# Three quarters of x loaded ahead of the last attention, into the place of weights that are no longer read

### Which function is being tuned?

```python
def reference(x, ctx_4096, pos_BxS2, mask_BxSxS2_ik0, g_xattn, g_ffn, ...):
    x = x + jnp.tanh(g_xattn[0]) * _L0_xattn_ref(_layernorm(x, axis=-1), ctx_4096, ...)
    x = x + jnp.tanh(g_ffn[0]) * _L0_ffn_ref(_layernorm(x, axis=-1), ...)
    x = x + jnp.tanh(g_xattn[1]) * _L1_xattn_ref(_layernorm(x, axis=-1), ctx_4096, ...)
    x = x + jnp.tanh(g_ffn[1]) * _L1_ffn_ref(_layernorm(x, axis=-1), ...)
    x = x + jnp.tanh(g_xattn[2]) * _L2_xattn_ref(_layernorm(x, axis=-1), ctx_4096, ...)
    x = x + jnp.tanh(g_ffn[2]) * _L2_ffn_ref(_layernorm(x, axis=-1), ...)
    x = x + jnp.tanh(g_xattn[3]) * _L3_xattn_ref(_layernorm(x, axis=-1), ctx_4096, ctx_4096,
                                                 pos_BxS2, mask_BxSxS2_ik0, ...)
    x = x + jnp.tanh(g_ffn[3]) * _L3_ffn_ref(_layernorm(x, axis=-1), ...)
    return x

def _L3_xattn_ref(query, key, value, position_ids, src_mask, Wq, Wk, Wv, Wo):   # 32 heads of 128, 8 key heads
    q = (query @ Wq).reshape(nb, q_len, H, D).transpose(0, 2, 1, 3)
    ...
    q = q * cos + _rotate_half(q) * sin
    k = k * cos + _rotate_half(k) * sin
    ...
    scores = jnp.einsum('bhqd,bhkd->bhqk', q, k) / jnp.sqrt(jnp.float32(D))
    scores = jnp.where(mask == 0, jnp.float32(-1000000000.0), scores)
    attn = jax.nn.softmax(scores, axis=-1)
    x = jnp.einsum('bhqk,bhkd->bhqd', attn, v)
    return x @ Wo
```

### What was edited?

X, its raw statistics and its means and variances get their places at the start of the program. X lies over the memory of the weights M, W0 and W1 of the first layers. Once these have been read for the last time, in the last turn, SyncE loads the three quarters of x that the earlier turns have stored. In that turn VectorE also takes the statistics of the first two quarters, between the input scaling of the third feed-forward layer and the products with its signs. The second stage loads only the last quarter, behind the first Wq, keys and values. TensorE begins that stage with 24 products of 512 columns into a bank of PSUM from which nobody reads them. A scratch tile of the first stage shrinks from five parts to three.

```diff
--- before.py
+++ after.py
@@ -531,7 +531,7 @@
             turned = sb("weights", [P, WIN, TP], stack=mine)
             qk1 = sb("products1", [P, TC, TP // 2, WIN], stack=mine)
             mx1, sum1 = sb("mx1", [P, TP], stack=mine), sb("sum1", [P, TP], stack=mine)
-            rec1, spare = sb("rec1", [P, TP], stack=mine), sb("spare", [P, 5 * TP], stack=mine)
+            rec1, spare = sb("rec1", [P, TP], stack=mine), sb("spare", [P, 3 * TP], stack=mine)
             vR = sb("vR", [P, 2, CH, SHIFTED], stack=mine)
             pR = sb("pR", [P, 2, 2, D], stack=mine)
             qs, oS = sb("qs", [P, 2, D], stack=mine), sb("oS", [P, D], stack=mine)
@@ -604,6 +604,8 @@
         route2_ready, comb2_cleared = signal("route2_ready", 1), signal("comb2_cleared", 1)
         y2_high, y2_split = signal("y2_high", 4), signal("y2_split", 4)
         x_done = signal("x_done", 4)
+        x_ahead = [new_semaphore(nc, w, f"early_x_ahead{t}") for t in range(TURNS - 1)]
+        counted = new_semaphore(nc, w, "early_counted")
         pos_in, hot_ready = signal("pos_in", 1, 16), signal("hot_ready", 1)
         table_in, row_ready = signal("table_in", 1, 16), new_semaphore(nc, w, "early_row_ready")
         rope_kept, minus_kept = signal("rope_kept", 1, 16), signal("minus_kept", 1, 16)
@@ -784,6 +786,12 @@
                 store(turn)
             attention1(TURNS - 1)
             load_positions(TURNS - 1)
+            banks.wait_filled(sp, TURNS - 1, "base", 1, QUAD - 1)
+            sp.wait_ge(stored.sem, (TURNS - 1) * QUAD * 16 + 1)
+            for t in range(TURNS - 1):
+                sp.dma_start(w["X"][:, t * QUAD:(t + 1) * QUAD, :],
+                             io["x_mid"][t * D:(t + 1) * D, :].rearrange("(t p) n -> p t n", p=P))\
+                  .then_inc(x_ahead[t], 16)
             store(TURNS - 1)
             rope_kept.wait(sp, TURNS - 1, 0)
             minus_kept.wait(sp, TURNS - 1, 0)
@@ -1853,6 +1861,14 @@
                 if more:
                     body(turn + 1, True, "lows", (2, 3))
                     body(turn + 1, True, "projected")
+                if not more:
+                    for t in range(TURNS - 1):
+                        dve.wait_ge(x_ahead[t], 16)
+                    for i in range(2 * QUAD):
+                        dve.bn_stats(w["xstats"][:, i, :], w["X"][:, i, :]).then_inc(counted, 1)
+                    for i in range(2 * QUAD):
+                        dve.wait_ge(counted, i + 1)
+                        dve.bn_aggr(w["xmv"][:, i, :], w["xstats"][:, i, :]).then_inc(counted, 1)
                 for j in range(QUAD):
                     banks.wait_filled(dve, turn, "sign2", j)
                     banks.drain(dve.tensor_tensor(osb[:, j, :], banks.bank("sign2", j), osb[:, j, :], ALU.mult),
@@ -1960,11 +1976,11 @@
         hs, hsT = sb("hs", [P, 2, LORA3]), sb("hsT", [LORA3, 2, P])
 
         mask_raw = sb("mask_raw", [P, TILES, SEQ], I32)
-        xstats, xmv = sb("xstats", [P, TILES, 6]), sb("xmv", [P, TILES, 2])
+        xstats, xmv = w["xstats"], w["xmv"]
         xvare, xrstd, xoffset = sb("xvare", [P, TILES]), sb("xrstd", [P, TILES]), sb("xoffset", [P, TILES])
 
         banks = Banks(nc, ctx, w, "la", plan, before, ends)
-        x_loaded = [signal(f"x_loaded{t}", 0, 16) for t in range(TURNS)]
+        x_loaded = signal("x_loaded", 0, 16)
         rope_loaded = [signal(f"rope_loaded{t}", 0, 16) for t in range(TURNS)]
         mask_loaded, first_q_loaded = signal("mask_loaded", 0, 16), signal("first_q_loaded", 0, 16)
         mean_step, root_step = signal("mean_step", 0), signal("root_step", 0)
@@ -2036,10 +2052,13 @@
         def quad(t):
             return slice(t * QUAD, (t + 1) * QUAD)
 
+        def means(t):
+            return t + 1 if t < 2 else 9 * (t - 1) + 2
+
         @block.sync
         def _(sp):
             def load_x(t):
-                x_loaded[t].send(sp.dma_start(
+                x_loaded.send(sp.dma_start(
                     w["X"][:, quad(t), :], io["x_mid"][t * PER:(t + 1) * PER, :].rearrange("(t p) n -> p t n", p=P)))
 
             def load_rope(t):
@@ -2056,13 +2075,10 @@
                     sp.dma_start(v2[SEQ * half:SEQ * half + SEQ, m, :, :, :].rearrange("p t b n -> p (t b n)"),
                                  io["v3"][bass.ts(at, SEQ), :]).then_inc(v_in[m].sem, 16)
 
-            load_x(0)
             first_q_loaded.send(load_q(sp, io, w, 0))
-            load_x(1)
             load_rope(0)
             load_k(0, 0)
             load_v(0, 0)
-            load_x(2)
             load_x(3)
             mask_loaded.send(sp.dma_start(mask_raw[:, :, :], io["mask"].rearrange("(t p) n -> p t n", p=P)))
             load_rope(1)
@@ -2248,6 +2264,10 @@
                             out_projection(turn, buffer, QUAD - 1, QUAD - 1, "last")
                         add_experts(i - 6)
 
+            unread = w["identh"][:, :].unsqueeze(1).to_broadcast([P, QUAD, P])
+            for _ in range(24):
+                pe.matmul(banks.ps[:, 7, :].rearrange("p (c n) -> p c n", c=QUAD), w["identh"][:, :], unread,
+                          start=True, stop=True)
             turn_first(0)
             for at, (place, which, step) in enumerate(FIRST[:6]):
                 if which is not None:
@@ -2496,7 +2516,7 @@
                     rstd_of(UNITS - 1)
 
             def root_of(t):
-                pool.wait_ge(mean_step.sem, 9 * t + 9)
+                pool.wait_ge(mean_step.sem, means(t))
                 root_step.send(pool.tensor_tensor(xvare[:, quad(t)], xmv[:, quad(t), 1],
                                                 w["eps"][:, :].to_broadcast([P, QUAD]), ALU.add))
                 pool.wait_ge(root_step.sem, 3 * t + 1)
@@ -2681,15 +2701,17 @@
                         final(i - 6)
 
             def first_statistics(t):
-                dve.wait_ge(x_loaded[t].sem, 16)
-                for j in range(QUAD):
-                    i = t * QUAD + j
-                    mean_step.send(dve.bn_stats(xstats[:, i, :], w["X"][:, i, :]))
-                for j in range(QUAD):
-                    i = t * QUAD + j
-                    dve.wait_ge(mean_step.sem, 9 * t + j + 1)
-                    mean_step.send(dve.bn_aggr(xmv[:, i, :], xstats[:, i, :]))
-                dve.wait_ge(mean_step.sem, 9 * t + 8)
+                if t >= 2:
+                    if t == TURNS - 1:
+                        dve.wait_ge(x_loaded.sem, 16)
+                    for j in range(QUAD):
+                        i = t * QUAD + j
+                        mean_step.send(dve.bn_stats(xstats[:, i, :], w["X"][:, i, :]))
+                    for j in range(QUAD):
+                        i = t * QUAD + j
+                        dve.wait_ge(mean_step.sem, means(t) - 9 + j + 1)
+                        mean_step.send(dve.bn_aggr(xmv[:, i, :], xstats[:, i, :]))
+                    dve.wait_ge(mean_step.sem, means(t) - 1)
                 mean_step.send(dve.tensor_scalar(xmv[:, quad(t), 0], xmv[:, quad(t), 0], -1.0, None, ALU.mult))
 
             def first_low(t):
@@ -2720,7 +2742,7 @@
             mean_step.send(dve.tensor_scalar(w["mask"][:, :, :], mask_raw[:, :, :], 0.0, MASKED, ALU.is_equal,
                                              ALU.mult))
             first_low(3)
-            dve.wait_ge(mean_step.sem, 9 * TURNS + 1)
+            dve.wait_ge(mean_step.sem, means(TURNS - 1) + 1)
             softmax(0, Steps(dve, first_step, 2, 0), ("score", "first"), 0, 0, 0)
             first_rotation(5)
             first_rotation(6)
@@ -2744,6 +2766,10 @@
         io["wkv3"] = nc.dram_tensor("wkv3", (KV, P, 4 * C * HD), HALF).ap()
         io["k3"] = nc.dram_tensor("k3", (KV * TURNS * P, QUAD * P), F32).ap()
         io["v3"] = nc.dram_tensor("v3", (KV * TURNS * SEQ, QUAD * 2 * HD), F32).ap()
+        for name, shape in (("xstats", [P, TILES, 6]), ("xmv", [P, TILES, 2])):
+            keep(whole, name, shape)
+        with ExitStack() as over:
+            keep(over, "X", [P, TILES, D])
         with ExitStack() as early:
             for name, cols in (("M", D), ("W0", D), ("W1", D), ("R0", R0 + LORA), ("R1", R1 + LORA), ("Wqd", 64),
                                ("Wkv", P)):
@@ -2761,7 +2787,7 @@
             with stage(nc, w):
                 early_layers(nc, io, w)
         w["prepared"]["stack"].close()
-        keep(whole, "X", [P, TILES, D])
+        keep(whole, "X_place", [P, TILES, D])
         with ExitStack() as attention:
             for name in ("xTh", "xTl"):
                 keep(attention, name, [P, C, TOKENS], HALF)
```

### What does the profiler show before the change?

How to read it: one execution, slowest core, us unless ns; L and a number is a source line. 1 busy time by engine, 2 the same in 40 slices (tenths; PEclk the granted TensorE clock), 3 DMA queues, 4 the chain that set the end, 5 groups by cost and what they waited for, 6 DMA issues and landing times. The chain is left out here.

```text
span 2007.7 us, 37794 instructions
## 1 busy us (share of the span) xinstructions
PE 1828.4 (91%) x14970; PEld 1040.8 (52%) x15120; DVE 1604.0 (80%) x2908; ACT 589.1 (29%) x1371; POOL 717.6 (36%) x810
## 2 busy tenths in 40 slices
PE   8779989999899898998947999999999999999986
PEld 6434565446654466454624555555555555555543
DVE  4678775987679876798738888888888888888895
ACT  2422242223432233322324222222222222222353
POOL 3530242302432114411125434444443434343552
PEclk9889999999999998999978999999999999999998
DMA  8658204472045601464045111021111111111011
GB/s 252 188 160 236 80 10 148 117 199 74 10 153 161 198 26 37 142 180 121 7 128 164 54 48 52 24 74 32 54 53 48 47 50 53 54 33 33 12 43 53
DMA packets 146493, 180.97 MB, mean 90 GB/s; under 512 B 47248, under 2 KB 84784, under 8 KB 146320
## 3 DMA queue, kind: packets, MB, share of 16 engines
q1 hardware_dynamic: 144304, 177.33, 30.2%
q10 hardware_dynamic: 2016, 1.22, 0.3%
HBM read 134.86 MB, written 43.66 MB: 89 GB/s over the span
## 5 line engine op out<-in xcount | busy, mean ns | idle before, releaser
L1426 POOL TENSOR_TENSOR early_vare<-early_mv,w_eps 128x1 f32<-128x1 f32 x96 | 30.9, 322 | 540.5 <-DVE early_mv L1537 531.1
L2450 POOL TENSOR_TENSOR la_q<-la_straight,la_rot 128x512 f32<-128x512 f32 x128 | 163.3, 1275 | 159.4 <-DVE la_rot L2544 159.4
L443 PE MATMUL la_ps<-w_xTl,w_wqh 128*128 128x512 bf16 x512 | 196.1, 383 | 23.5 <-issue 18.3
L444 PE MATMUL la_ps<-w_xTh,w_wql 128*128 128x512 bf16 x511 | 195.4, 382 | 0.0
L443 PE MATMUL la_ps<-w_wol,la_oTh 128*128 128x512 bf16 x512 | 194.0, 379 | 0.3
L444 PE MATMUL la_ps<-w_woh,la_oTl 128*128 128x512 bf16 x512 | 194.0, 379 | 0.0
L442 PE MATMUL la_ps<-w_woh,la_oTh 128*128 128x512 bf16 x506 | 191.8, 379 | 0.9 <-DVE la_oTl L2572 0.9
L2463 POOL TENSOR_TENSOR la_p<-la_s,la_rec 128x256 f32<-128x256 f32 x128 | 90.3, 705 | 272.4 <-DVE la_rec L2565 272.4
L2350 ACT ACTIVATE la_oTh<-la_ps 128x256 bf16<-128x256 f32 x256 | 84.2, 381 | 292.9 <-PE la_ps L2229 292.9
L442 PE MATMUL la_ps<-w_xTh,w_wqh 128*128 128x512 bf16 x389 | 149.6, 385 | 7.5 <-DVE la_rot L2544 3.9
L1703 DVE TENSOR_TENSOR early_products<-early_pR,early_vR 128x4096 f32<-128x4096 f32 x32 | 140.1, 4420 | 18.1 <-DMA early_pR<-scr_p 13.2
(11 more groups left out here) (354 smaller groups left out, 4663.5 us busy)
## 6 DMA issues: line engine op xcount, KB each, us to landing
early_vR<-scr_v SPq DMA_DIRECT2D x128, 257.0 KB, 5.7
early_wkv<-wkv SPq DMA_DIRECT2D x32, 512.0 KB, 4.5
la_v<-v SPq DMA_DIRECT2D x64, 256.0 KB, 3.8
k<-early_ctxt SPq DMA_DIRECT2D x32, 256.0 KB, 3.9
v<-early_ctxt SPq DMA_DIRECT2D x64, 128.0 KB, 2.8
scr_p<-early_weights SPq DMA_DIRECT2D x16, 512.0 KB, 5.2
early_pR<-scr_p SPq DMA_DIRECT2D x32, 256.0 KB, 3.9
w_raw_q<-in_Wq SPq DMA_DIRECT2D x8, 1024.0 KB, 7.5
```

The lines of the kernel that those rows point to most:

```text
L443: pe.matmul(out, lh[c], rl[c], start=False, stop=False)
L444: ins = pe.matmul(out, ll[c], rh[c], start=False, stop=(last and c == n - 1))
L2450: rope_sum.send(pool.tensor_tensor(dst, straight[:, slot, :], rot[:, slot, :], ALU.add))
```

### How fast was the old version?

| | before |
|---|---|
| time, median of 3 runs (lowest to highest) | 2014.16 us (2009.43 to 2020.78) |
| time of the profiled execution, and its span | 2009.42 us, 2007.7 us |
| TensorE (PE), VectorE (DVE) busy | 1828.4 us (91%), 1604.0 us (80%) |
| ScalarE (ACT), GpSimd (POOL) busy | 589.1 us (29%), 717.6 us (36%) |
| mean granted clock of TensorE | 0.969 of full speed |

### What did the forecast say?

The prediction took the seam's wait for x, then VectorE's nearly unbroken work from the first rotation, as the bound. That rotation comes 9.4 us earlier, 9 kept: 2014.2 - 9 = 2005 us, range 1999 to 2012.

### Faster or slower?

About level: a run takes 0.31% less time than it did.

| | before | after |
|---|---|---|
| time, median | 2013.16 us (2006.28 to 2020.78, 20 runs) | 2006.53 us (2001.87 to 2012.84, 20 runs) |
| ratio, 95% interval | | 0.9969 (0.9961 to 0.9978) |
| span of the profiled execution | 2007.7 us | 2005.3 us |
| TensorE, VectorE busy | 1828.4 us, 1604.0 us | 1838.3 us, 1602.8 us |
| mean granted clock | 0.969 | 0.969 |

The kernel is 6.2 us faster by the ratio (0.0031 x 2013.16; 4.4 to 7.9 us). The forecast was 2005 us, 9 us faster. The measured time lies inside the stated range of 1999 to 2012 us, and 0.31% is in the class "within 0.5%", which had the chance 0.47.

What follows compares the result with a forecast made beforehand.

Steps and rivals of the forecast that it cites:

- the loads out of the way: Seam between first layers and last attention: three of four loads of x removed, where the second quarter takes 11.42 us.
- The loads cost nothing where they went: Last turn of the first layers: the moved loads and statistics are counted as nothing; about 5.7 us of work fits.
- the moved statistics fit into VectorE's idle 5.68 us: Last turn of the first layers, ahead of the first sign product: about 5.7 us of work fits, counted as nothing.
- the eight statistics left the opening: Start of the last attention: eight statistics, two times 2.47 us and the small aggregates, are removed from VectorE.
- The sum: Opening of last attention: idle products end 1044.2, transposes 1046.2, low halves 1047.3, projection 1050, first rotation 1050.3 instead of 1059.73.
- the idle products leave TensorE on the high clock for the first projection: Opening of last attention: 24 products, nine slow and fifteen fast, take 7.2 us; the projection then runs twelve times 0.22.
- what moves the first rotation moves the rest: VectorE, last attention: nearly without pause from first rotation to about 1090, so 9 of the 9.4 us are kept.
- The strongest way to slower: All 24 products on the low clock (10.3 us), and moved statistics push the last store 5.7 us: some 2017 us.

### Why was the prediction right, and where its 9 us shrank?

The forecast was 2005 us, 9 us below the kernel before. Measured were 2006.53 us: 6.2 us faster by the ratio (4.4 to 7.9 us), inside the stated range of 1999 to 2012. The part of the mechanism that carries the gain, the loads out of the way, was right. What the forecast expected of the idle products, the high clock in the first projection, was wrong.

**The cause.** What made the kernel faster is that three quarters of x are in SBUF when the last attention begins. With these loads alone, the statistics where they had been and no idle products, the kernel took 0.9957 of the time before (0.9941 to 0.9972), and the stretch from the last stores of the first layers to the first softmax took 43.96 us for 51.47. The kernel before with the idle products alone added had the ratio 0.9998 (0.9980 to 1.0016), so these products gain nothing by themselves; the moved statistics can't be tried without the loads. The loads and Wq's place at the head of the queue, which comes with them, were not tried apart.

**The loads cost nothing where they went: right.** They are issued at 959.5 us, when the DMA engines are nearly idle (0.04 of their time in 955 to 980 us before, 0.39 after). From an instruction of ScalarE some 16 us ahead of them to the first store of x's last quarter it took 88.14 us, and 88.47 us before (1031.14 - 943.00 and 1031.05 - 942.58). In all eight profiles, six of them with the loads there, it took 88.0 to 88.7 us.

**The step "the moved statistics fit into VectorE's idle 5.68 us": right there, and it missed the end of the stage.** VectorE takes the first sign product without an idle time ahead of it, and ahead of the second it waits 1.04 us for TensorE, where it had waited 1.49. But the stage ends 5.36 us after its first store in the profiles with the moved statistics and 4.9 in those without, four of each. By which way the statistics cost that 0.5 us isn't known.

**That the eight statistics left the opening counted for nothing.** The sum had a first rotation that starts at 1050.3, and named them among what is removed. With the statistics put back into the last attention the stretch from the first store to the first softmax took 45.94 us, the same as with them moved (the end of the first layers 0.46 shorter, the opening of the last attention 0.46 longer); in the kernels without idle products it took 43.96 us with them back and 44.32 with them moved. VectorE waits there for the first transposed tile (8.53 us in the changed kernel), does both sets in that wait, and has 3.25 us of it left.

**The step "the idle products leave TensorE on the high clock for the first projection": wrong.** The products took 7.67 us where the sum had 7.2, eleven of them at 0.43 us and not nine; that they ended at 1044.2 us as in the sum is luck, as they also started 0.5 us sooner than it had them. The transposes behind them did run fast (1.91 us for sixteen, 3.68 before). Then TensorE stood idle for a little over 2 us (the transposes end at 1045.95, the projection's first weights are loaded at 1048.12). The clock fell with the projection's first products: they follow one another after 0.43 us from 1048.53 on, and after 0.22 only from 1051.5. So the first rotation started at 1052.59, not 1050.3. Some 0.8 us of that are a later start of the projection: the sum had it at 1047.3, where VectorE's low halves were to end; they ended at 1047.79, and its first weights were loaded at 1048.12. The other 1.5 us are the clock: with ten more products in that idle time the projection ran at 0.22 us throughout and the rotation started 14.55 us into the stage in place of 16.08. The Trainium skill, "TensorE: Matmul & The Clock Gate", Part 1: The HAM clock gate, says that the slow clock is the default and activity releases it. The traces here agree: behind the idle time the clock fell to 0.43 us a product, came back 3.4 us into the projection, and held at 0.22 us throughout where the idle time was filled.

**The step "what moves the first rotation moves the rest": wrong by 1.7 us.** From the first rotation to the first softmax the kernel took 22.79 us before and 24.49 after. VectorE waited 1.36 us for GpSimd's rotation sum where it had waited 0.46, and 1.75 for ScalarE's high halves of the third quarter where it had waited 0.40 (2.25 us more; one rotation of the keys ran 0.58 us shorter). Behind the second wait stands TensorE's clock again: all twelve products of the fourth projection took 0.43 us, in the kernel before the high clock was back after seven at the most. With idle products ahead of both the first and the fourth projection this wait was gone and the stretch took 22.76 us.

**The idle products that the change adds are no help; the traces say that they cost some 1.5 us.** Three pairs of kernels differ in them alone: the change, the change with the statistics back in the last attention, and the kernel before. The opening of the last attention (from its first transfer to the first softmax) was 1.60, 1.99 and 1.40 us longer with them (40.57 against 38.97, 41.03 against 39.04, 48.00 against 46.60), each time with the fourth projection wholly on the low clock, and without them about half on it. Each kernel has one profile, and the whole times point the same way without settling it: ratios 0.9969, 0.9968 and 0.9998 with them, 0.9955, 0.9957 and 1 without, with intervals that overlap. Why products that end 19 to 26 us ahead of that projection move the clock's rise in it wasn't tried. That they hold up the transposes (these start 7.5 us into the stage, 4.2 without them) costs next to nothing, as ScalarE, which comes next, first waits for the load of Wq: its high halves start 8.17 us into the stage with the products and 8.00 without. So behind the loads of x it is Wq's that comes next.

**The strongest way to slower**, products that run on the low clock throughout and a late last store, didn't occur: 7.67 us for the products, not 10.3, and the way to the first store took as long as before (88.14 and 88.47 us).

So of the 9.4 us by which the first rotation was to come sooner, 0.8 went to the later start of the first projection, 1.5 to the clock in it and 1.7 to the waits behind that rotation. The 0.5 us by which the first layers ended later are not among them: the sum had the idle products start at about 1037.0 (1044.2 less 7.2), and they started at 1036.54. 5.4 are left; the stretch from the stores to the softmax, which begins with the first store, is 5.5 us shorter in the trace, inside the interval of the times. The profiled spans differ by 2.4 us alone, since the last 925.2 us of the profiled kernel before, from that softmax on, took 928.0 to 929.2 us in all seven others, one of which has the same code there.

### What carries over to other kernels?

A load that opens a stage can go ahead of the barrier as soon as its place is dead; that, with the load of Wq first in the queue, made the stretch from the last stores to the first softmax 7.5 us shorter here. Ask of every other part of such a change whether the engine it relieves isn't waiting anyway. After the first wait is gone, price the next ones in their order (here the load of Wq, the high and low halves of x, the clock), as the earlier start is not passed on whole. Idle products kept the high clock here only for what followed at once; put them into the wait directly ahead of the work that is to run fast, or leave them out.

### What did the runs show of the hardware that was not expected?

- After 9.6 us of products and transposes and an idle time of little over 2 us TensorE fell to 0.43 us for a 512-column product, and it came back 3.4 us after the projection's start. The fall need not show in the first product: in three kernels the first one or two products behind an idle time of 2.20 to 3.62 us still took 0.22 us.
- After the same idle 3.45 us ahead of the fourth projection the high clock came back in the seventh product in one kernel and in none of the twelve in another, which differ only in products that ended 19 us earlier.
- Sixteen small VectorE instructions more in a stage went with an end of the stage 0.43 to 0.5 us later, though VectorE's last work ended at the same distance from the stores: its wait for the barrier was 3.61 to 3.62 us with them, and 3.17 in the two kernels that had the loads ahead but not the statistics.
